# Graph network kernel: nodes over 128 partitions of 98 rows instead of 112 of 112, with the dense matrix in contiguous pieces

## The chip, the core and the metric

The kernel runs on one core of one Trainium2 chip, as one program. The metric is the device time of one execution in microseconds (us). Engines are named as the profile names them: PE (TensorE, with PEld for its weight loads), DVE (VectorE), ACT (ScalarE), POOL (GpSimd) and SP (SyncE).

## The reference

There are 12500 nodes with 48 features, and 412500 edges sorted by destination (200000 random ones in both directions, and a loop at each node), all float32.

```python
h = relu(layernorm(x));  x = x + relu(segment_sum(edge_weight * (h @ w)[src], dst) + b)
h = relu(layernorm(x));  x = x + segment_sum(edge_weight * h[src], dst)
h = relu(layernorm(x));  x = x + A(A(h)),   A(h) = segment_sum(edge_weight * h[src], dst)
h = relu(layernorm(x));  x = x + (1 + eps) * h + segment_sum(relu(h[src] + edge_attr), dst)
```

So there are four weighted sums over the edges with the same weights and ends, and one sum with features of the edges.

## The kernel before, in words

**Where nodes lie.** Node n lies on partition n // 112, as row n % 112 of that partition, in `x_sb` and `h_sb`, both [112, 112, 48] (`Q` = 112 partitions, `T` = 112 rows). `h_rows` in DRAM holds h by node. `acc` [48, 12608] holds the sums with features on partitions and nodes along the row.

**Gathered edges.** Edges come in groups of 1024, four to a round, 101 rounds. For a group POOL issues eight indirect DMAs (`gather`, L546), each of which fetches 128 rows of 192 B from `h_rows`. DVE makes one-hot columns times the weight (L557), PE multiplies (eight matmuls of 64 columns, L572), and DVE adds the window of 64 destinations into `acc` (L585). Four groups are in flight (`RING`). The gather of a group waits for `multiplied` of the same slot one round before.

**Dense edges.** The first 64 rounds of edges are not gathered in the weighted sums. They are added up once into two dense matrices in DRAM (`dense0`, `dense1`) with source node by destination node, as 18 blocks each of 224 destinations (`WIDE`). A block has 14 pieces (`PIECES`); a piece holds, for each partition, 8 source rows (`LOW`) by 224 destinations, 1792 floats. In DRAM a partition's 14 pieces of a block lie one behind the other, and within a piece the eight source rows of one destination are neighbours. So one load of a piece (L696, SP's queue, 784 KB, seven slots in `arena`) takes 112 stretches of 7168 B, 100352 B apart, and PE's moving operand for one source row (`piece[:, l, :]`, L705) has a step of 8 floats. `multiply_block` (L708) makes for each piece eight matmuls of 48 x 224, which put even `l` into PSUM partitions 0 to 47 and odd `l` into 64 to 111 of one bank; each float32 matmul is two records in the trace. DVE adds both halves into `acc` (L720). `multiply_both` (L724) lays one block beside one round of gathered edges: three or four pieces, then one group, four times.

**Order of the program.** `prepare` loads and turns the edge lists; for the two dense groups DVE works out each edge's place in the matrix (L302 to L318) by shift and mask. Then come `update` and sum in turn. `update` turns `acc` back to nodes on partitions (one transpose or matmul for each of 112 rows, `column`, step 112, L388), adds, norms in two halves on DVE and ACT, and stores h to `h_rows` (L490) in two halves. The first sum (`building_sum`) also builds the matrices: SP fills them with zeros (L901, 252 DMAs of 1568 KB), POOL gathers 19 rounds, then scatters the edges with 2048 indirect DMAs that add 128 numbers each (L838), the first 1024 after the first matrix is zero, while PE takes the first matrix's 18 blocks by themselves; then 18 rounds of gathers run beside the second matrix's 18 blocks. The next three sums (`dense_sum`) run 36 blocks beside 36 rounds, and one round more. The last sum (`edge_sum` with features) gathers all 101 rounds, with `edge_attr` loaded by SP (L651).

Of the kernel before, what the change touches and what calls it, by code (L numbers as in the profile page):

```python
# [5 lines left out]
def gnn_kernel(nc, x, src, dst, edge_attr, edge_weight, weight, bias, eps, out):  # L6
# [44 lines left out]
    LAST_P, LAST_T = divmod(N, T)  # L51
    LAST_P16 = LAST_P // 16 * 16
    ACC = NP + WINDOW
# [24 lines left out]
    h_tiles = h_dram.rearrange("(p t) d -> p t d", t=T)  # L78
    dense = [nc.dram_tensor(f"dense{g}", [TILES * SOURCE_LINES * PIECE, 1], fp32).ap()
             for g in range(DENSE_GROUPS)]  # L80
    dense_fills = [m.rearrange("(t p a f) o -> t a p (f o)", t=TILES, p=Q, a=FILLS) for m in dense]
    dense_pieces = [m.rearrange("(t p b f) o -> t b p (f o)", t=TILES, p=Q, b=PIECES) for m in dense]

    ctx = ExitStack()
    with ctx:
# [27 lines left out]
        arena = sb("arena", [P, SLOTS * PIECE])  # L113
        scratch = arena[0:Q, 0:T * D].rearrange("p (t d) -> p t d", d=D)
        pieces = arena[:, :].rearrange("p (b f) -> p b f", b=SLOTS)
# [12 lines left out]
        def prepare():  # L128
# [15 lines left out]
            assert cut[0] <= SLOTS * PIECE  # L144
# [17 lines left out]
            with nc.Block() as block:  # L162
# [50 lines left out]
                @block.scalar  # L213
                def _(act):
                    act.dma_start(w_sb[:, :], weight).then_inc(small_loaded, 16)
                    act.dma_start(bias_sb[:, :], bias.rearrange("(a d) -> a d", a=1)
                                  .to_broadcast([P, D])).then_inc(small_loaded, 16)
                    act.dma_start(eps_sb[:, :], eps.rearrange("(a d) -> a d", a=1)
                                  .to_broadcast([P, 1])).then_inc(small_loaded, 16)
                    act.wait_ge(x_pad_set, 1)  # L220
                    for p0, p1 in ((0, LAST_P16), (LAST_P16, LAST_P)):
                        act.dma_start(x_sb[p0:p1, :, :], x[p0 * T:p1 * T, :]
                                      .rearrange("(p t) d -> p t d", t=T)).then_inc(x_loaded, 16)
                    act.dma_start(x_sb[LAST_P:LAST_P + 1, 0:LAST_T, :], x[LAST_P * T:N, :]
                                  .rearrange("(p t) d -> p t d", p=1)).then_inc(x_loaded, 16)
# [10 lines left out]
                    act.wait_ge(x_loaded, 48)  # L236
# [26 lines left out]
                def _(dve):  # L263
# [10 lines left out]
                    for g in range(GROUPS):  # L274
# [24 lines left out]
                        if g < DENSE_GROUPS:  # L299
# [10 lines left out]
                            step(dve.tensor_scalar(high, raw_src, LOW_BITS, None, ALU.logical_shift_right))  # L310
# [59 lines left out]
        def update(kind, first=False):  # L370
# [3 lines left out]
            cuts = [T * i // PARTS for i in range(PARTS + 1)]  # L374
# [3 lines left out]
            with nc.Block() as block:  # L378
                if not first:
                    @block.tensor  # L380
                    def _(pe):

                        for i, (t0, t1) in enumerate(tiles):
                            if i >= 4:
                                pe.wait_ge(acc_used, i - 3)
                            for t in range(t0, t1):
                                turned = banks[4 + i % 4][0:Q, (t - t0) * D:(t - t0 + 1) * D]
                                column = acc[:, t:t + (Q - 1) * T + 1:T]  # L388
                                if kind == "project":
# [95 lines left out]
                def _(sp):  # L485
                    for part in range(PARTS):
                        c0, c1 = cuts[part], cuts[part + 1]
                        sp.wait_ge(rows_ready, part + 1)
                        if kind != "last":
                            sp.dma_start(h_tiles[:, c0:c1, :], h_sb[:, c0:c1, :]).then_inc(rows_stored, 16)  # L490
                        else:
                            for p0, p1 in ((0, LAST_P16), (LAST_P16, LAST_P)):
                                sp.dma_start(out[p0 * T:p1 * T, :].rearrange("(p t) d -> p t d", t=T)
                                             [:, c0:c1, :], x_sb[p0:p1, c0:c1, :]).then_inc(rows_stored, 16)
                            c1 = min(c1, LAST_T)
                            sp.dma_start(out[LAST_P * T:N, :].rearrange("(p t) d -> p t d", p=1)
                                         [:, c0:c1, :], x_sb[LAST_P:LAST_P + 1, c0:c1, :]).then_inc(rows_stored, 16)
                    sp.wait_ge(rows_stored, 16 * PARTS * (3 if kind == "last" else 1))
# [199 lines left out]
        def multiply_block(pe, u, b0, b1):  # L698
# [303 lines left out]
```

## Time and profile before

| | |
|---|---|
| median of 3 runs | 15549.84 us |
| lowest and highest run | 15476.67 and 15642.49 us |
| span of the profiled execution | 15537.9 us |
| PE busy | 8050.8 us, 52% |
| POOL busy | 10892.9 us, 70% |
| DVE busy | 2540.0 us, 16% |
| read from HBM and written | 1901.01 MB and 420.11 MB |

The profile is of one execution, and gives its span; its time is that span and what lies around it, which the profile does not give, and the runs stand about 12 us above the span in their median. Busy times are sums over the records of an engine. Matmul records are pipelined and their ends are modelled, so the distance from start to start says more than the length of one. The granted clock is a share of 2.4 GHz: 1.00 is that level, 0.50 is 1.2 GHz.

### The profile page before, as it was taken

Reading aid. Unit: us, or ns where it says so; the run is one execution under the profiler, and the core shown is the slowest. Engines: PE = TensorE matmul, PEld = TensorE weight load, DVE = VectorE, ACT = ScalarE, POOL = GpSimd, SP = SyncE. Lnnn points to the kernel's source line nnn. Section 1 sums busy time; section 2 is a strip of 40 time slices with the busy share of each in tenths; the row PEclk is TensorE's granted clock in tenths of the full one; section 3 lists DMA queues with packets and bytes.
Section 4 is the critical chain, followed back from the end, with each engine's and each line's share of the span. In section 5 each row is a group of like instructions: output and inputs, shape, how many; then the busy total and the mean of one; then the engine's idle time right before and its main releaser. Section 6 shows DMA issues by size and latency. Waiting matters only on the chain. (4 is left out here: it accounts for less than half of the span.)

```text
span 15537.9 us, 155669 instructions
## 1 busy us (share of the span) xinstructions
PE 8050.8 (52%) x48972; PEld 4696.0 (30%) x48972; DVE 2540.0 (16%) x10021; ACT 617.1 (4%) x3422; POOL 10892.9 (70%) x10045
## 2 busy tenths in 40 slices
PE   1100000333447989999899998999921111111112
PEld 1100000111113555555455554555521111111111
DVE  4200000000001121111211112111122222222222
ACT  0000000000000000000000000000000000000000
POOL 5777888788887646666566666666667777777776
PEclk5555555666678989999999999999955555555555
DMA  7999222544557869888788898999811111111111
GB/s 235 313 289 269 0 0 0 102 87 87 100 103 184 245 185 252 245 245 244 200 248 245 244 245 208 241 243 250 245 39 38 38 39 38 38 38 39 38 38 39
DMA packets 901978, 2322.55 MB, mean 149 GB/s; under 512 B 465937, under 2 KB 645244, under 8 KB 872246
## 3 DMA queue, kind: packets, MB, share of 16 engines
q1 hardware_dynamic: 351541, 2121.99, 47.3%
q0 software_dynamic: 549888, 197.51, 11.4%
q10 hardware_dynamic: 496, 2.43, 0.1%
q8 instruction: 22, 0.36, 0.0%
q14 instruction: 31, 0.25, 0.0%
HBM read 1901.01 MB, written 420.11 MB: 149 GB/s over the span
## 5 line engine op out<-in xcount | busy, mean ns | idle before, releaser
L546 POOL DMA_INDIRECT rows<-h_rows,src_idx x7968 | 7637.7, 959 | 3611.5 <-issue 3504.2
L708 PE MATMUL bank<-arena,h_sb 112*48 112x224 f32 x32256 | 6655.0, 583 | 3250.1 <-DMA arena<-dense 2123.4
L708 PEld LDWEIGHTS bank<-arena,h_sb 112*48 112x48 f32 x32256 | 3253.8, 141 | 6246.4 <-issue 4026.8
L838 POOL DMA_INDIRECT dense<-place_w_now,place_now x2048 | 3189.6, 1557 | 749.4 <-issue 612.2
L572 PE MATMUL bank<-select,rows 128*48 128x64 f32 x15936 | 1480.5, 266 | 4121.2 <-DVE acc L585 2432.1
L572 PEld LDWEIGHTS bank<-select,rows 128*48 128x48 f32 x15936 | 1383.6, 161 | 4474.4 <-issue 4233.7
L557 DVE TENSOR_SCALAR select<-iota_now,dst_w 128x64 f32<-128x64 f32 x7968 | 1740.2, 313 | 123.5 <-issue 88.7
L585 DVE TENSOR_TENSOR acc<-acc,bank 48x64 f32 x996 | 213.2, 214 | 4591.8 <-PE bank L572 3781.4
L638 DVE TENSOR_TENSOR rows<-rows,arena 128x384 f32<-128x384 f32 x404 | 227.8, 564 | 2793.4 <-DMA rows<-h_rows,src_idx 2768.5
L527 ACT ACTIVATE src_idx<-edge_ends 128x8 int32 (+1 forms) x996 | 200.8, 202 | 10683.9 <-DVE select L557 5610.7
L850 DVE TENSOR_SCALAR place_now<-place 128x32 int32 (+1 forms) x64 | 13.0, 203 | 3724.7 <-DMA dense<-place_w_now,place_now 3724.7
L720 DVE TENSOR_TENSOR acc<-acc,bank 48x224 f32 x288 | 111.0, 385 | 1672.3 <-PE bank L708 1663.9
L609 ACT ACTIVATE rows<-rows 128x384 f32<-128x384 f32 x404 | 211.0, 522 | 3821.9 <-DVE rows L638 3821.9
L531 ACT ACTIVATE dst_w<-edge_w 128x8 f32 (+1 forms) x996 | 199.6, 200 | 0.2 <-issue 0.2
L529 ACT ACTIVATE dst_w<-edge_ends 128x8 f32 (+1 forms) x996 | 194.8, 196 | 0.2 <-issue 0.2
L404 POOL MEMSET acc<- 48x12608 f32 x4 | 42.4, 10599 | 82.4 <-PE bank L390 42.5
L400 POOL COPY iota_now<-iota 128x64 f32<-128x64 f32 x5 | 1.2, 235 | 92.2 <-POOLq L958 44.4
L392 PE MATMUL bank<-ident,acc 48*112 48x48 f32 x448 | 45.2, 293 | 25.1 <-PEq L755 11.6
L392 PEld LDWEIGHTS bank<-ident,acc 48*112 48x112 f32 x448 | 44.1, 191 | 26.4 <-issue 15.7
L178 POOL MEMSET arena<- 128x1024 int32 x1 | 1.0, 952 | 65.2 <-DVEq L319 65.2
L390 PE MATMUL bank<-w_sb,acc 48*112 48x48 f32 x224 | 42.8, 386 | 5.9 <-PEq L958 5.9
L390 PEld LDWEIGHTS bank<-w_sb,acc 48*112 48x112 f32 x224 | 42.7, 280 | 6.1 <-issue 6.1
(86 smaller groups left out, 356.6 us busy)
## 6 DMA issues: line engine op xcount, KB each, us to landing
arena<-dense SPq DMA_DIRECT2D x2016, 784.0 KB
dense<-arena SPq DMA_DIRECT2D x252, 1568.0 KB, 10.8
rows<-h_rows,src_idx POOLq DMA_INDIRECT x7968
arena<-edge_attr SPq DMA_DIRECT2D x402, 192.0 KB, 2.4
dense<-place_w_now,place_now POOLq DMA_INDIRECT x2048, 3.0
h_rows<-h_sb SPq DMA_DIRECT2D x10, 1176.0 KB
x_sb<-x ACTq DMA_DIRECT2D x1, 2016.0 KB
out<-x_sb SPq DMA_DIRECT2D x2, 1008.0 KB
```

The source lines that it names most:

```text
L527: act.activation(src_idx[:, r, :], edge_ends[:, s, 1, :].rearrange("p s j -> p (s j)"), ACT.Copy).then_inc(idx_staged, 1)
L529: act.activation(dst_w[:, r, 0, :], edge_ends[:, s, 0, :].rearrange("p s j -> p (s j)"), ACT.Copy).then_inc(dst_staged, 1)
L531: act.activation(dst_w[:, r, 1, :], edge_w[:, s, :].rearrange("p s j -> p (s j)"), ACT.Copy).then_inc(dst_staged, 1)
L546: pool.indirect_dma_start(rows[:, r, j, :], None, h_dram[:, :], bass.IndirectOffsetOnAxis(ap=src_idx[:, r, j:j + 1], axis=0),).then_inc(ga ...
L557: last = dve.tensor_scalar(select[:, r % SELECTS, j, :], iota_now[:, :], dst_w[:, r, 0, j:j + 1], dst_w[:, r, 1, j:j + 1] if weighted else ...
L572: last = pe.matmul(banks[r][0:D, 0:WINDOW], rows[:, r, j, :], select[:, r % SELECTS, j, :], start=(j == 0), stop=(j == CHUNKS - 1))
L585: dve.tensor_tensor(window, window, banks[r][0:D, 0:WINDOW], ALU.add).then_inc(added, 1)
L609: act.activation(rows[:, r, :, :], rows[:, r, :, :], ACT.Relu)\
L638: dve.tensor_tensor(rows[:, r, :, :], rows[:, r, :, :], features[:, r, :, :], ALU.add).then_inc(summed, 1)
L708: last = pe.matmul(banks[4][half:half + D, 0:WIDE], h_sb[:, b * LOW + l, :], piece[:, l, :], start=(b == 0 and l < 2), stop=(b == PIECES - ...
L720: dve.tensor_tensor(part, part, banks[4][64 * half:64 * half + D, 0:WIDE], ALU.add)\
L838: pool.indirect_dma_start(dense[g][:, :], bass.IndirectOffsetOnAxis(ap=place_now[:, k, m, q:q + 1], axis=0), place_w_now[:, k, m, q:q + 1] ...
```

## The change

Node n now lies on partition (n % 896) // 7, in block n // 896, as row n % 7 of it: `Q` = 128 partitions, 14 blocks of seven rows, `T` = 98. A piece of the dense matrix has 7 source rows by 224 destinations for each of 128 partitions, 6272 B, the source row outside and the destination inside. The 128 partitions of a piece lie one behind the other in DRAM, as do those of a fill. A fill and a piece hold as many bytes as before, and the matrices are as large. `x`, `out` and `h_rows` are moved in runs of seven rows (1344 B), the last block of 852 nodes apart from the others. The shift and mask by 8 become a multiplication by 1/7 with two corrections.

```diff
-    LOW_BITS = 3
-    LOW = 1 << LOW_BITS
+    LOW = 7
     PIECES = 14
     T = PIECES * LOW
     Q = -(-N // T)
+    BLOCK = Q * LOW
...
-    h_tiles = h_dram.rearrange("(p t) d -> p t d", t=T)
+    h_tiles = h_dram.rearrange("(b p l) d -> p b l d", b=PIECES, l=LOW)
...
-    dense_fills = [m.rearrange("(t p a f) o -> t a p (f o)", t=TILES, p=Q, a=FILLS) for m in dense]
-    dense_pieces = [m.rearrange("(t p b f) o -> t b p (f o)", t=TILES, p=Q, b=PIECES) for m in dense]
+    dense_fills = [m.rearrange("(t a p f) o -> t a p (f o)", t=TILES, p=Q, a=FILLS) for m in dense]
+    dense_pieces = [m.rearrange("(t b p f) o -> t b p (f o)", t=TILES, p=Q, b=PIECES) for m in dense]
...
-                            step(dve.tensor_scalar(high, raw_src, LOW_BITS, None, ALU.logical_shift_right))
+                            step(dve.tensor_scalar(high, raw_src, 1.0 / LOW, None, ALU.mult))
+                            step(dve.scalar_tensor_tensor(low, high, -float(LOW), raw_src, ALU.mult, ALU.add))
+                            step(dve.tensor_scalar(apart, low, 0.0, None, ALU.is_lt))
+                            step(dve.tensor_tensor(high, high, apart, ALU.subtract))
+                            step(dve.scalar_tensor_tensor(low, apart, float(LOW), low, ALU.mult, ALU.add))
...
-                            step(dve.tensor_scalar(low, raw_src, LOW - 1, None, ALU.bitwise_and))
-                            step(dve.scalar_tensor_tensor(low, over, float(LOW), low, ALU.mult, ALU.add))
+                            step(dve.scalar_tensor_tensor(low, low, float(WIDE), over, ALU.mult, ALU.add))
...
-                                column = acc[:, t:t + (Q - 1) * T + 1:T]
+                                n0 = t // LOW * BLOCK + t % LOW
+                                column = acc[:, n0:n0 + (Q - 1) * LOW + 1:LOW]
...
-                            sp.dma_start(h_tiles[:, c0:c1, :], h_sb[:, c0:c1, :]).then_inc(rows_stored, 16)
+                            sp.dma_start(h_tiles[:, b0:b1, :, :].rearrange("p b l d -> p b (l d)"),
+                                         h_sb[:, cuts[part]:cuts[part + 1], :]
+                                         .rearrange("p (b l) d -> p b (l d)", l=LOW)).then_inc(rows_stored, 16)
...
-                piece = pieces[0:Q, b % SLOTS, :].rearrange("p (n l) -> p l n", l=LOW)
+                piece = pieces[0:Q, b % SLOTS, :].rearrange("p (l n) -> p l n", l=LOW)
                 for l in range(LOW):
                     half = 64 * (l % 2)
```

The loads of `x` and the stores of `out` follow the same layout, with three DMAs for the last block.

## Rows read from the trace of the kernel before

**Rows 1.** Windows by stage: length, busy us by engine (records), clock, DMA share, GB/s

```profile
905.00:4841.00 3936.00, 821.20 (x4048) 341.19 (x4048) 36.76 (x182) 0.42 (x3) 3189.58 (x2048) 0.60 0.49 97
4841.00:5737.00 896.00, 882.39 (x5184) 493.22 (x5184) 163.19 (x668) 30.36 (x204) 544.65 (x576) 0.99 0.88 242
5817.00:7615.00 1798.00, 1771.51 (x10432) 994.89 (x10432) 338.38 (x1404) 65.13 (x441) 1120.11 (x1184) 0.99 0.89 241
9492.00:11306.00 1814.00, 1778.80 (x10432) 940.86 (x10432) 342.07 (x1404) 61.95 (x440) 1119.00 (x1184) 0.99 0.97 239
11358.00:15513.00 4155.00, 772.27 (x6464) 697.47 (x6464) 910.83 (x4040) 329.93 (x1610) 3155.17 (x3234) 0.50 0.17 38
```

**Rows 2.** Lines and SP's waits (us, times, longest), 6000-7400; L720, 5800-7616

```profile
L708 PE MATMUL bank<-arena,h_sb 112*48 112x224 f32 x6372 | 1315.9, 583 | 6.3 <-DVE acc L720 6.3
...
SPq L696 <- PE bank L708: 1169.3, 398, 4.0
...
L720 DVE TENSOR_TENSOR acc<-acc,bank x72: 378/386/391, 5872.6 to 7595.9; 48x224 f32 x72
```

**Rows 3.** Timeline of PE, 6523 to 6537 us: start, us, line, operation

```profile
6523.02 1.02 PE L572 MATMUL bank<-select,rows 128*48 128x64 f32 x15
6523.82 0.58 PE L708 MATMUL bank<-arena,h_sb 112*48 112x224 f32 x1
6523.88 0.22 PE L572 MATMUL bank<-select,rows 128*48 128x64 f32 x1
6523.93 13.09 PE L708 MATMUL bank<-arena,h_sb 112*48 112x224 f32 x63
```

**Rows 4.** Windows of L708 alone: PE and PEld busy (records), granted clock, DMA, GB/s

```profile
2898.50:2902.50 4.00, 4.00 (x22) 1.83 (x20) 0.50 1.03 280
6527.00:6531.00 4.00, 4.00 (x22) 2.33 (x20) 1.00 0.71 208
```

**Rows 5.** Timeline of PE in the last stage (granted clock 0.50)

```profile
12006.07 1.91 PE L572 MATMUL bank<-select,rows 128*48 128x64 f32 x16 [8.40 <-DVE acc L585]
```

**Rows 6.** L546 by stage: ns min/median/max, first and last start

```profile
L546 POOL DMA_INDIRECT rows<-h_rows,src_idx x608: 947/952/1134, 137.2 to 901.0; - x152
...
L546 POOL DMA_INDIRECT rows<-h_rows,src_idx x576: 939/945/1018, 4841.2 to 5694.5; - x192
...
L546 POOL DMA_INDIRECT rows<-h_rows,src_idx x1184: 939/945/1022, 5817.6 to 7605.7; - x198
...
L546 POOL DMA_INDIRECT rows<-h_rows,src_idx x1184: 939/945/1022, 7667.5 to 9456.3; - x198
...
L546 POOL DMA_INDIRECT rows<-h_rows,src_idx x1184: 939/945/996, 9492.5 to 11296.2; - x198
...
L546 POOL DMA_INDIRECT rows<-h_rows,src_idx x3232: 940/945/1330, 11358.3 to 15496.3; - x191
```

**Rows 7.** DMA of 5832-5862, 9550-10450, 6000-7400, and slices of 70-74 us

```profile
DMA packets 2002, 8.27 MB, mean 276 GB/s; under 512 B 544, under 2 KB 933, under 8 KB 2001
...
DMA packets 51199, 217.33 MB, mean 241 GB/s; under 512 B 13471, under 2 KB 22911, under 8 KB 51196
...
DMA packets 80511, 344.39 MB, mean 246 GB/s; under 512 B 21012, under 2 KB 35604, under 8 KB 80510
...
GB/s 0 0 0 0 0 0 0 287 41 0 164 123 246 82 328 205 164 328 164 328 246 492 369 410 492 328 492 410 328 492 369 410 410 410 369 410 451 246 205 246
```

**Rows 8.** Scatters, L838, and POOL's wait before the first

```profile
L838 POOL DMA_INDIRECT dense<-place_w_now,place_now x2048: 1555/1557/1634, 914.7 to 4839.3; - x187
...
  DMA dense<-arena: 12.8, 1
```

**Rows 9.** Lines of the whole span, and edge_attr's loads in the last stage

```profile
L448 DVE TENSOR_TENSOR h_sb<-x_sb,arena 112x2688 f32<-112x2688 f32 x8 | 23.7, 2958 | 0.3
...
L311 DVE SCALAR_TENSOR_TENSOR arena<-arena 128x1024 int32<-128x1024 int32 x2 | 2.5, 1226 | 0.1
...
arena<-edge_attr SPq DMA_DIRECT2D x98, 192.0 KB, 2.3
```

More of the change, by code:

```diff
@@ L49, in gnn_kernel @@
     Q = -(-N // T)
+    BLOCK = Q * LOW
     NP = Q * T
-    LAST_P, LAST_T = divmod(N, T)
+    LAST_B, LAST_ROWS = divmod(N, BLOCK)
+    LAST_P, LAST_L = divmod(LAST_ROWS, LOW)
     LAST_P16 = LAST_P // 16 * 16
+    assert Q == P and LAST_B == PIECES - 1 and LAST_P16 < LAST_P and LAST_L > 0
     ACC = NP + WINDOW
@@ L110, in gnn_kernel @@
         base_now = sb("base_now", [1, S], int32)
-        arena = sb("arena", [P, SLOTS * PIECE])
+        ARENA = max(SLOTS * PIECE, 12 * SUPER)
+        arena = sb("arena", [P, ARENA])
         scratch = arena[0:Q, 0:T * D].rearrange("p (t d) -> p t d", d=D)
-        pieces = arena[:, :].rearrange("p (b f) -> p b f", b=SLOTS)
+        pieces = arena[:, 0:SLOTS * PIECE].rearrange("p (b f) -> p b f", b=SLOTS)
         features = arena[:, 0:RING * CHUNKS * D].rearrange("p (r j d) -> p r j d", r=RING, j=CHUNKS)
@@ L143, in prepare @@
             ends = part(4)
-            assert cut[0] <= SLOTS * PIECE
+            assert cut[0] <= ARENA
             turned = [banks[i][:, 0:HALF * P].rearrange("p (j s) -> p j s", j=HALF) for i in range(2)]
@@ L235, in _ @@
                     act.wait_ge(small_loaded, 48)
-                    act.wait_ge(x_loaded, 48)
+                    act.wait_ge(x_loaded, 64)
                 @block.tensor
@@ L373, in update @@
             PARTS = 2
-            cuts = [T * i // PARTS for i in range(PARTS + 1)]
+            blocks = [PIECES * i // PARTS for i in range(PARTS + 1)]
+            cuts = [LOW * b for b in blocks]
             tiles = [(t, min(t + PER_BANK, cuts[i + 1])) for i in range(PARTS)
@@ L486, in _ @@
                     for part in range(PARTS):
-                        c0, c1 = cuts[part], cuts[part + 1]
+                        b0, b1 = blocks[part], blocks[part + 1]
+                        whole = min(b1, LAST_B)
                         sp.wait_ge(rows_ready, part + 1)
                         if kind != "last":
-                            sp.dma_start(h_tiles[:, c0:c1, :], h_sb[:, c0:c1, :]).then_inc(rows_stored, 16)
-                        else:
[L492 to L497, printed above, removed]
@@ L498, in _ @@
-                    sp.wait_ge(rows_stored, 16 * PARTS * (3 if kind == "last" else 1))
+                            sp.dma_start(h_tiles[:, b0:b1, :, :].rearrange("p b l d -> p b (l d)"),
+                                         h_sb[:, cuts[part]:cuts[part + 1], :]
+                                         .rearrange("p (b l) d -> p b (l d)", l=LOW)).then_inc(rows_stored, 16)
+                        else:
+                            sp.dma_start(out[b0 * BLOCK:whole * BLOCK, :]
+                                         .rearrange("(b p l) d -> p b (l d)", p=P, l=LOW),
+                                         x_sb[:, b0 * LOW:whole * LOW, :]
+                                         .rearrange("p (b l) d -> p b (l d)", l=LOW)).then_inc(rows_stored, 16)
@@ new lines, in _ @@
+                    if kind == "last":
+                        n0, t0 = LAST_B * BLOCK, LAST_B * LOW
+                        for p0, p1 in ((0, LAST_P16), (LAST_P16, LAST_P)):
+                            sp.dma_start(out[n0 + p0 * LOW:n0 + p1 * LOW, :].rearrange("(p l) d -> p l d", l=LOW),
+                                         x_sb[p0:p1, t0:T, :]).then_inc(rows_stored, 16)
+                        sp.dma_start(out[n0 + LAST_P * LOW:N, :].rearrange("(p l) d -> p l d", p=1),
+                                     x_sb[LAST_P:LAST_P + 1, t0:t0 + LAST_L, :]).then_inc(rows_stored, 16)
@@ L500, in update @@
+                    sp.wait_ge(rows_stored, 16 * (PARTS + (3 if kind == "last" else 0)))
             with nc.Block() as block:
```

12 lines of the change are left out of this document (8 added, 4 removed).

## The prediction

> **What bounds the kernel now.** I read the busy times by stage first. The 15537.9 us span falls into a build stage, three dense sums of about 1800 us each, and a last edge sum of 4155 us that uses neither the dense matrix nor its layout [rows 1]. In the dense sums, and in the 896 us that end the build stage, PE is busy 98 to 99% at a granted clock of 0.99, and DMA 0.87 to 0.97. A busy PE may still be waiting, so next come the waits: over 1400 us of the first sum, 6372 records of the dense matmul had 6.3 us of idle time before them, while SP waited 1169.3 us for PE to free a slot [rows 2]. PE is the bound and the loads are held back. One block takes (7595.9 - 5872.6) / 35 = 49.2 us, by the first and last of 72 adds, two a block [rows 2].
>
> What fills a block: the 63 records from 6523.93 come (13.09 - 0.58) / 62 = 202 ns apart [rows 3]. A block has 112 matmuls of two records: 224 x 0.202 = 45.2 us. The other 4.0 us are four groups of 16 edge matmuls (0.9 us each) and their joints.
>
> Two things about the 202 ns. First, it is two lanes. Even and odd `l` write different PSUM halves; a dense record starts at 6523.82 before the last edge record at 6523.88, and the edge records keep their pace [rows 3]. So each lane takes 404 ns a record. Second, the clock doesn't set it: 22 records in 4.0 us at granted clock 0.50, and 22 at 1.00 [rows 4]. The edge matmuls, whose moving operand is contiguous, do follow the clock: (1.91 - 0.31) / 15 = 107 ns for 64 columns at 0.50 [rows 5], (1.02 - 0.22) / 14 = 57 ns at 1.00 [rows 3]. Per column and lane that is 1.80 ns with a 32-byte step and 0.89 ns without. I take it that the step costs the difference.
>
> **What the change does to a block.** It has 14 x 7 = 98 matmuls in place of 112. Of the seven `l` of a piece four go to the even lane, which so keeps 56 matmuls, 112 records, as before; the odd lane falls from 56 to 42. What PE gains hangs on the record alone, unless a lane runs faster while the other rests. Bounds for PE:
> - contiguous records at 187 ns (half of 107 x 224 / 64) to 200 ns (57 x 224 / 64), lanes together: 112 x 0.187 to 0.200 + 4.0 = 25 to 26.4 us;
> - the same records, but the lanes taking turns: 196 x 0.187 to 0.200 + 4.0 = 40.7 to 43.2 us;
> - record unchanged at 404 ns in its lane: 112 x 0.404 + 4.0 = 49.2 us.
>
> I take one of the first two, by the edge records, the nearest contiguous rows.
>
> Then the gathers are late next. POOL issues 32 a round, each about 0.95 us and 0.30 us of issue, and one round runs beside each block. Where nothing holds POOL it needs (901.0 - 137.2) / 607 = 1.258 us each at the start and (15496.3 - 11358.3) / 3231 = 1.281 us in the last stage [rows 6]: 40.3 to 41.0 us a round. In the sums they now come every 1.51 us, paced by PE. I take 1.281, since DVE is busy beside them in the sums too.
>
> Loads: a block reads 14 x 784 KB = 11.24 MB, its gathers 32 x 128 x 192 B = 0.79 MB; 12.03 MB in 41.0 us is 293 GB/s. With the present rows a full queue gave 276 GB/s at the start of the first sum and 241 in the first half of the third, against 246 in the steady first sum, where PE held it [rows 7]. Neither is enough. But loads of the form that the pieces will have, 128 partitions from one contiguous stretch, stood at 328 to 492 GB/s in the 0.1 us slices from 72.1 to 73.7 us [rows 7], if only for two 512 KB loads. I take 293 or more as given; the bounds are 241 (49.9 us a block) and some 400 (30 us).
>
> On this the Trainium skill's page "SBUF — State Buffer", section "Door 1", can be weighed: partitions share 16 ports, eight each, and 0 to 111 leave some ports half used but eight partitions on the others. By that rule the eight rows of a full port get an eighth shorter, and the 276 GB/s become 315, 38.2 us a block; by the burst, 30 us. Neither is above the gathers' 41.0.
>
> **The sum**, against the profiled execution (span 15537.9 us; the median of the runs shown, 15549.84, lies 12 above, and I put those 12 around the new span too):
> - Dense sums: 1183 gaps x 1.281 = 1515 us from first gather to last, against 1788.1, 1788.8 and 1803.7 [rows 6]: -273, -273, -288, together -834.
> - End of the build: 575 x 1.281 = 737 against 853.3 [rows 6], and the 42 us from the last gather to the stage's end (5694.5 to 5737), in which PE catches up, shrink to the 9 or so of the sums: -116 - 33 = -149.
> - The build up to 4841 us: 2048 scatters by POOL, 1.56 us each and unchanged in number [rows 8]. The fills hide behind POOL's gathers: the first scatter waited 12.8 us for them [rows 8]. Faster fills give at most these 12.8; fills priced by row (8 where 7 were, over 775 us) would cost 111. I take 0: bytes per DMA engine and per fill are the same.
> - Updates between the sums: wide DVE instructions of 56 columns x 48 go to 49, 2.96 us to 2.59 [rows 9]; eight in each of four updates, and the adds beside them: -15. The transposes: 98 with 128 columns of weights for 112 with 112, even. The five updates store h_rows in runs of 1344 B for 10752 B: at the pace of edge_attr's loads, runs of 1536 B, 192 KB in 2.3 us [rows 9], the second 1176 KB would take 14 us, at most +70 in all, and 0 at the least; a load that short is mostly latency, so I take +2.
> - Preparation: in each of two groups three wide DVE instructions become six, of at most 1.23 us [rows 9], on the chain that sets its end: 0 to +7, I take +7. The last stores are three more small issues: +2.
>
> Together -834 - 149 - 15 + 2 + 7 + 2 = -987: span 14551, time **14563**, which I round to 14560.
>
> **Rivals.**
> - *The loads bind.* For it: with the queue full the present rows gave no more than 276 GB/s, and the burst that speaks against it is 1 MB long [rows 7]. At 276 a block takes 43.6 us: 3 x 36 x 5.6 + 18 x 5.6 = 706 saved, 14840. At 241 nothing is saved. Chance 0.14, mostly near the former.
> - *The lanes take turns at the slow end*, 43.2 us a block: 126 x 6.0 = 756 saved, 14790. Against it: the edge records at 57 ns did not slow when a dense record began beside them [rows 3]. Chance 0.08.
> - *The record stays at 404 ns.* The step was not its cause, and the even lane has as many records as before: no gain in the blocks, 15545. For it: no row shows a dense record without the step. Against it: 1.80 beside 0.89 ns a column. Chance 0.07.
> - *The clock.* A PE done in 26 of 41 us rests between its groups. In the build stage with its long rests the mean granted clock was 0.60 [rows 1]. At 0.50 throughout the even lane would need 112 x 0.373 + 4 x 1.9 = 49.4 us a block: 126 x 0.2 = 25 us more, 15570. Against it: a PE that falls behind works without rest, and then the clock was 0.99 [rows 1]. Chance 0.04. The Trainium skill's "TensorE: Matmul & The Clock Gate", section "Loop structure matters more than you think", warns of just this, waits for DMA between the matmuls that let the clock fall. By that rule alone the gain would be lost; the trace shows it only in stages where PE is busy a fifth of the time or less [rows 1].
> - *The other side: a load is priced by its row.* Each DMA engine handles 8 rows of 6272 B a piece in place of 7 of 7168 B. If a row costs the same whatever its length, the rates with a full queue fall by 7/8: 276 to 241 (49.9 us a block, +0.7 x 126 = +88) and 241 to 211 (57.0 us, +980). It decides from 244 GB/s down, where 12.03 MB take longer than 49.2 us. For it: nothing in the rows shows long rows at two lengths. Against it: the burst of 4 KB rows, shorter still, was faster. Chance 0.05, about 15640 to 16530.
>
> That leaves 0.62 for the forecast.
>
> **Range and chances.** The forecast's own range: gathers at 1.258 us save another 1183 x 3 x 0.023 + 13 = 95, fills 13: 14450 below; joints between POOL and PE that are both nearly full may cost 1 us a block, 14690 above. To hold eight in ten I take in the loads at 276 and the lanes in turn, and some way towards a lower rate: **14440 to 14960**. Outside lie the unchanged record, the clock, row prices and the slow loads. One per cent, 155 us, is about what a measurement of this kernel can tell, its runs reaching from 15477 to 15642. Faster: 0.62 + 0.08 + 0.14 of the loads' case = 0.84. Within 1%: 0.07 + 0.04 = 0.11. Slower: 0.05.
>
> **What would show it.** Right: L708 records some 95 to 100 ns apart in the mean or PE idle with gathers as releaser; L546 every 1.25 to 1.29 us through the sums; adds of L720 every 40 to 42 us; DMA near 290 GB/s with a share well under 0.9. Wrong: L708 idle before `arena<-dense` in the sums and DMA share at 1 (loads); L720 still every 49 us with PE unbroken and 196 records a block (record or lane); granted clock under 0.9 in the sums (clock); L720 over 49.2 us with DMA at 1 (rows).

## The result, and the profile after

The changed kernel takes 14304.94 us (median of four runs, 14302.17 to 14305.72) against 15546.2 us (four runs, 15476.67 to 15642.49): ratio 0.9206, 95% interval 0.9162 to 0.9251. The span of its profiled execution is 14303.9 us, 1234 less than before, where I had put 987. The time is below the range that I gave.

The windows by stage, as in [rows 1] (length; busy us of PE, PEld, DVE, ACT and POOL, each with its records; granted clock, DMA share, GB/s):

```profile
905.00:4767.00 3862.00, 429.27 (x3544) 287.30 (x3544) 36.34 (x181) 0.43 (x3) 3187.25 (x2048) 0.56 0.42 81
4767.00:5495.00 728.00, 533.58 (x4680) 411.69 (x4680) 160.91 (x667) 30.36 (x204) 544.30 (x577) 0.85 0.84 297
5578.00:7066.00 1488.00, 1068.93 (x9424) 828.12 (x9424) 337.35 (x1404) 65.28 (x443) 1117.86 (x1184) 0.84 0.82 292
...
8630.00:10118.00 1488.00, 1075.86 (x9424) 831.71 (x9424) 337.00 (x1404) 61.72 (x438) 1117.83 (x1184) 0.84 0.82 292
10170.00:14280.00 4110.00, 772.28 (x6464) 697.57 (x6464) 910.80 (x4031) 329.38 (x1604) 3112.25 (x3232) 0.50 0.21 39
```

A dense sum went from about 1800 to 1488 us. PE is busy 1069 of the 1488, where it had been busy 1772 of 1798. Its records fell only from 10432 to 9424, so it is the length of a record that fell. Which engine took over is read from the gathers, as in [rows 6] (L567 is the line that was L546; duration ns min/median/max, first and last start):

```profile
L567 POOL DMA_INDIRECT rows<-h_rows,src_idx x576: 940/944/1020, 4767.6 to 5485.9; - x192
...
L567 POOL DMA_INDIRECT rows<-h_rows,src_idx x1184: 940/944/1005, 5578.8 to 7056.3; - x198
...
L567 POOL DMA_INDIRECT rows<-h_rows,src_idx x1184: 940/944/1022, 7115.3 to 8592.6; - x198
...
L567 POOL DMA_INDIRECT rows<-h_rows,src_idx x1184: 940/944/1013, 8630.3 to 10107.7; - x198
...
L567 POOL DMA_INDIRECT rows<-h_rows,src_idx x3232: 940/944/1333, 10167.3 to 14264.5; - x191
```

Four stretches have one pace: (7056.3 - 5578.8) / 1183 = 1.249 us a gather, 0.944 of duration and 0.305 of issue. The groups of lines in 6000 to 7000 us (busy and mean, then idle time before and its releasers) tell the same, against [rows 2]:

```profile
L567 POOL DMA_INDIRECT rows<-h_rows,src_idx x801 | 756.2, 944 | 244.2 <-issue 236.2 <-ACT src_idx L548 5.2 <-PE bank L593 2.7
L729 PE MATMUL bank<-arena,h_sb 128*48 128x224 f32 x4906 | 623.1, 386 | 3.6 <-DVE acc L741 3.6
...
L593 PE MATMUL bank<-select,rows 128*48 128x64 f32 x1600 | 148.9, 266 | 259.6 <-DMA rows<-h_rows,src_idx 259.4
```

and SP's waits in the same stretch, and the adds of the whole first sum (L741, two a block):

```profile
SPq L717 <- PE bank L729: 789.9, 350, 9.9
```

```profile
L741 DVE TENSOR_TENSOR acc<-acc,bank x72: 378/386/393, 5623.5 to 7020.3; 48x224 f32 x72
```

POOL waits for almost nothing (5.2 + 2.7 us in 1000) and so sets the pace. PE now waits, 259.4 us, and for gathered rows; its dense matmuls (L729, before L708) still never wait for a load, and SP still waits for PE to free a slot. A block takes (7020.3 - 5623.5) / 35 = 39.9 us, before 49.2: 32 gathers of 1.249 us are 40.0.

PE's timeline, as in [rows 3], shows one such turn:

```profile
6521.78 1.00 PE L593 MATMUL bank<-select,rows 128*48 128x64 f32 x15
6522.57 0.39 PE L729 MATMUL bank<-arena,h_sb 128*48 128x224 f32 x1
6522.62 0.22 PE L593 MATMUL bank<-select,rows 128*48 128x64 f32 x1
6522.67 4.70 PE L729 MATMUL bank<-arena,h_sb 128*48 128x224 f32 x41
6532.80 1.81 PE L593 MATMUL bank<-select,rows 128*48 128x64 f32 x15 [5.42 <-DMA rows<-h_rows,src_idx]
6534.30 0.61 PE L729 MATMUL bank<-arena,h_sb 128*48 128x224 f32 x1
```

The 42 records from 6522.57 are three pieces, 24 in the even lane and 18 in the odd one: (6527.37 - 0.39 - 6522.57) / 23 = 0.192 us a record in its lane, where it was 0.404. (By the starts of all records the commonest distance in a lane is 0.189 us, before 0.404; the joint with the edge records makes the rest.) Then PE rests 5.42 us for a gather, and what comes first after the rest is slower (15 edge records in 1.81 us for 1.00, a dense record shown with 0.61 for 0.39): the granted clock is 0.50 from 6532.8 to 6534.6 us, and was 1.00 before the rest.

The loads with a full queue (GB/s of forty slices, of the 30 us in which the first matrix begins to be read, then totals), against [rows 7]:

```profile
GB/s 226 385 410 393 410 410 393 393 393 385 385 382 351 385 402 385 385 402 393 377 393 360 393 402 377 402 385 393 385 385 377 377 402 393 379 385 402 402 368 385
DMA packets 3846, 11.54 MB, mean 385 GB/s; under 512 B 2009, under 2 KB 2009, under 8 KB 3844
```

And the build, against [rows 8]: all scatters (L859) and SP's issues of the fills (L922):

```profile
L859 POOL DMA_INDIRECT dense<-place_w_now,place_now x2048: 1554/1556/1633, 914.6 to 4765.8; - x187
```

```profile
L922 SPq DMA_DIRECT2D dense<-arena x252: 332/332/426, 142.6 to 1181.4; - x126
```

The last fill was issued at 1181.4 us, before at 1518.1: 252 x 1.606 MB in 1038.8 us are 389 GB/s, in 1378.2 they were 294.

**Where the 1234 us came from**, by first and last starts of POOL's gathers and scatters in the two traces:

| stretch | before | after | gain | predicted |
|---|---|---|---|---|
| three dense sums, first to last gather | 1788.1, 1788.8, 1803.7 | 1477.5, 1477.3, 1477.4 | 948 | 834 |
| end of the build, first to last gather, and the last window's add | 853.3 + 40.7 | 718.3 + 9.6 | 166 | 149 |
| first scatter to first gather behind the scatters | 3926.5 | 3853.0 | 74 | 0 |
| last sum, first to last gather | 4138.0 | 4097.2 | 41 | 0 |
| updates, preparation, end | | | 5 | 4 |

### The profile page after: what moved, and what is told of

It reads as the page before. It is cut to its first block and busy times, and to the rows that moved or that the text cites. A ratio compares the mean times of both kernels' runs of the same rounds, so it can differ in the third digit from the quotient of the medians.

```text
span 14303.9 us, 147419 instructions
## 1 busy us (share of the span) xinstructions
PE 5210.6 (36%) x44856; PEld 4125.3 (29%) x44856; DVE 2521.4 (18%) x10015; ACT 614.6 (4%) x3422; POOL 10842.3 (76%) x10045
## 3 DMA queue, kind: packets, MB, share of 16 engines
q1 hardware_dynamic: 397225, 2121.99, 39.2%
## 5 line engine op out<-in xcount | busy, mean ns | idle before, releaser
L567 POOL DMA_INDIRECT rows<-h_rows,src_idx x7968 | 7589.6, 953 | 2523.5 <-issue 2379.2
L729 PE MATMUL bank<-arena,h_sb 128*48 128x224 f32 x28224 | 3579.7, 387 | 3539.6 <-DMA arena<-dense 2096.9
L729 PEld LDWEIGHTS bank<-arena,h_sb 128*48 128x48 f32 x28224 | 2554.5, 134 | 4368.6 <-DMA arena<-dense 2120.4
L859 POOL DMA_INDIRECT dense<-place_w_now,place_now x2048 | 3187.6, 1556 | 675.8 <-issue 613.4
L593 PE MATMUL bank<-select,rows 128*48 128x64 f32 x15936 | 1686.2, 289 | 5437.2 <-DMA rows<-h_rows,src_idx 2062.8
L593 PEld LDWEIGHTS bank<-select,rows 128*48 128x48 f32 x15936 | 1528.2, 179 | 5688.2 <-issue 4821.9
L741 DVE TENSOR_TENSOR acc<-acc,bank 48x224 f32 x288 | 111.0, 386 | 893.1 <-PE bank L729 884.8
L405 PE MATMUL bank<-ident,acc 48*128 48x48 f32 x392 | 50.0, 320 | 19.6 <-PEq L776 11.4
L405 PEld LDWEIGHTS bank<-ident,acc 48*128 48x128 f32 x392 | 48.8, 218 | 20.9 <-issue 15.6
L403 PE MATMUL bank<-w_sb,acc 48*128 48x48 f32 x196 | 45.3, 426 | 6.7 <-PEq L979 6.7
L403 PEld LDWEIGHTS bank<-w_sb,acc 48*128 48x128 f32 x196 | 45.2, 322 | 6.9 <-issue 6.9
```

Of the source, the lines that this page charges most:

```text
L567: pool.indirect_dma_start(rows[:, r, j, :], None, h_dram[:, :], bass.IndirectOffsetOnAxis(ap=src_idx[:, r, j:j + 1], axis=0),).then_inc(ga ...
L593: last = pe.matmul(banks[r][0:D, 0:WINDOW], rows[:, r, j, :], select[:, r % SELECTS, j, :], start=(j == 0), stop=(j == CHUNKS - 1))
L729: last = pe.matmul(banks[4][half:half + D, 0:WIDE], h_sb[:, b * LOW + l, :], piece[:, l, :], start=(b == 0 and l < 2), stop=(b == PIECES - ...
L741: dve.tensor_tensor(part, part, banks[4][64 * half:64 * half + D, 0:WIDE], ALU.add)\
L859: pool.indirect_dma_start(dense[g][:, :], bass.IndirectOffsetOnAxis(ap=place_now[:, k, m, q:q + 1], axis=0), place_w_now[:, k, m, q:q + 1] ...
```

## The experiments

Each is the changed kernel with one edit, or the kernel before where it says so. "Pace" is the mean distance of two gathers in a sum, and 32 of them are a block.

**e1: the step put back.** The operand again has a step, of 7 floats; partitions, lanes and loads stay as changed.

```diff
-  step(dve.scalar_tensor_tensor(low, low, float(WIDE), over, ALU.mult, ALU.add))
+  step(dve.scalar_tensor_tensor(low, over, float(LOW), low, ALU.mult, ALU.add))
-  piece = pieces[0:Q, b % SLOTS, :].rearrange("p (l n) -> p l n", l=LOW)
+  piece = pieces[0:Q, b % SLOTS, :].rearrange("p (n l) -> p l n", l=LOW)
```

> The changed kernel with the seven source rows of a destination neighbours again, so that the moving operand has a step of 7 floats; partitions, whole pieces and fills as changed. Theory (the step sets the record): a lane's record goes from 189 back to about 404 ns, the even lane keeps 112 records a block, so 112 x 0.404 + 4 = 49.2 us a block and about 14305 + 126 x 9.0 = 15440 us. Rival A (the partitions or the whole pieces gave the gain): 40.2 us a block, 14305 us. Rival B (step, but the lanes share one stream, so that all 196 records count alike): 196 x 0.202 + 4 = 43.6 us a block, 14735 us.

15330.64 us, beside 15503.49 for the kernel before. The window of 900 us in the first sum, and the dense matmul's group in it:

```profile
6000.00:6900.00 900.00, 896.20 (x4792) 393.91 (x4791) 172.92 (x712) 33.41 (x225) 557.02 (x590) 1.00 0.76 246
```

```profile
L729 PE MATMUL bank<-arena,h_sb 128*48 128x224 f32 x3608 | 845.2, 580 | 3.8 <-DVE acc L741 3.8
```

PE is the bound again, busy 896 of 900 us at granted clock 1.00, with a pace of (7478.6 - 5705.0) / 1183 = 1.499 us, 48.0 us a block. Only the step differs, and a lane's records are 400 ns apart again. So the step is the price of a record. That the block hardly fell below the 49.2 of before, though it has 98 matmuls for 112, fits two lanes of which the even one kept its 56.

**e2: as e1, with the lanes made even.** The half is chosen by `b * LOW + l`, so that each lane gets 49 matmuls a block.

```diff
-  half = 64 * (l % 2)
+  at = b * LOW + l
+  half = 64 * (at % 2)
...
-  start=(b == 0 and l < 2), stop=(b == PIECES - 1 and l >= LOW - 2))
+  start=(at < 2), stop=(at >= PIECES * LOW - 2))
```

> The kernel with the step of 7 floats, and the PSUM half chosen by the row's number in the whole block instead of in its piece, so that both lanes get 49 of the 98 matmuls. Theory (each lane has its own pace): 98 records in a lane, 98 x 0.404 + 4 = 43.6 us a block, about 14735 us, where the uneven lanes gave 15440. Rival (the lanes share one stream): no difference between this kernel and the one with uneven lanes.

14647.43 us. The same window:

```profile
6000.00:6900.00 900.00, 895.38 (x5393) 552.07 (x5391) 192.36 (x797) 37.51 (x252) 628.29 (x664) 1.00 0.83 277
```

Pace 1.333 us, 42.7 us a block: 98 records of 0.400 in each lane are 39.2, and 3.5 of edges. PE is still busy throughout, but does more in the same time. A lane neither waits for the other nor speeds up when the other rests. With the contiguous operand the uneven lanes cost nothing, since PE isn't the bound.

**e3: the operand alone.** The kernel before (112 partitions, pieces and fills as they were), with the contiguous operand only.

```diff
-  step(dve.scalar_tensor_tensor(low, over, float(LOW), low, ALU.mult, ALU.add))
+  step(dve.scalar_tensor_tensor(low, low, float(WIDE), over, ALU.mult, ALU.add))
-  piece = pieces[0:Q, b % SLOTS, :].rearrange("p (n l) -> p l n", l=LOW)
+  piece = pieces[0:Q, b % SLOTS, :].rearrange("p (l n) -> p l n", l=LOW)
```

> The kernel before with the contiguous moving operand alone (place and operand view; 112 partitions, pieces 100352 B apart per partition as before). Theory (with the record at 189 ns the old loads bind): between 276 and 241 GB/s, 43.6 to 49.9 us a block, PE waiting for arena<-dense, 14840 to 15550 us. Rival (the operand is all of the gain in the sums, the loads keep up at 299 GB/s): 40.2 us a block by the gathers, about 14420 us, the rest of the gain being the build stage's 74 us and the last sum's 41.

15216.11 us. PE's timeline, the dense matmul's group and the window of 6100 to 7500 us:

```profile
6500.81 1.72 PE L708 MATMUL bank<-arena,h_sb 112*48 112x224 f32 x16 [1.31 <-DMA arena<-dense]
6504.08 1.72 PE L708 MATMUL bank<-arena,h_sb 112*48 112x224 f32 x16 [1.55 <-DMA arena<-dense]
```

```profile
L708 PE MATMUL bank<-arena,h_sb 112*48 112x224 f32 x7361 | 817.3, 365 | 465.0 <-DMA arena<-dense 462.7 <-DVE acc L720 1.4
```

```profile
6100.00:7500.00 1400.00, 934.86 (x9457) 586.35 (x9456) 302.93 (x1252) 58.91 (x396) 1004.29 (x1061) 0.98 1.04 282
```

A piece's 16 records take 1.72 us (eight in each lane: 7 x 0.189 + 0.39 = 1.71), and then PE waits for the next piece, 462.7 us of 1400, with the DMA engines full (share 1.04) at 282 GB/s. So the record has its 189 ns at 112 partitions too, and here my rival *the loads bind* holds. Its paces are 1.317, 1.366 and 1.434 us in the three sums. The sums gain 230, 172 and 107 us where the changed kernel gains 311, 312 and 326, and the second half of the scatters, beside which the first matrix is read, takes 2167 us for 1947.

**e4: pieces not in one stretch.** Back to a partition's 14 pieces one behind the other, as before, at 128 partitions. The places of the edges are left as they are, so matrix rows meet other nodes' features, and the sums are of other numbers at the same work.

```diff
-  dense_pieces = [m.rearrange("(t b p f) o -> t b p (f o)", ...
+  dense_pieces = [m.rearrange("(t p b f) o -> t b p (f o)", ...
```

> The changed kernel with each partition's 14 pieces of a block one behind the other in DRAM again (rows 87808 B apart); 128 partitions and the contiguous operand stay. Theory (spread rows slow the loads): 241 to 276 GB/s, 43.6 to 49.9 us a block, 14730 to 15520 us. Rival (the 128 partitions make the loads fast): 40.2 us a block, 14305 us, DMA share as in the changed kernel.

14311.55 us. The window shows no difference:

```profile
6000.00:6900.00 900.00, 665.87 (x5869) 516.04 (x5867) 204.24 (x846) 39.91 (x269) 680.30 (x721) 0.84 0.84 301
```

Whether the 128 stretches of a load lie one behind the other or 87808 B apart does not matter where gathers set the pace. Nor does it with a full queue. The 30 us in which this kernel begins to read its first matrix have 384 GB/s, for 385 in the changed kernel:

```profile
DMA packets 3843, 11.51 MB, mean 384 GB/s; under 512 B 2011, under 2 KB 2011, under 8 KB 3841
```

**e5: fills not in one stretch**, the same for the fills, at 128 partitions.

```diff
-  dense_fills = [m.rearrange("(t a p f) o -> t a p (f o)", ...
+  dense_fills = [m.rearrange("(t p a f) o -> t a p (f o)", ...
```

> The changed kernel with the fills' rows spread in DRAM as before (each partition's seven stretches one behind the other); the pieces stay whole. Theory (spread rows slow the fills, and fills beside the first half of the scatters hold these up): fills end near 1520 us instead of 1181, the first 1024 scatters take about 1977 us instead of 1912, 14370 us. Rival (128 partitions made the fills fast, or the fills do not hold the scatters): scatters 1912 us, 14305 us.

14339.24 us, beside 15530.5. I had thought the spread rows to be why the fills were slow before. They are not: the last fill is issued at 1182.5 us, and the scatters take as long as in the changed kernel (1909.7 us for the first 1024, which were 1912.4). The 34 us over the changed kernel come from the last sum, where nothing was touched: it takes 39 us more, 4135.9 for 4097.2 from first to last gather. What that sum's gathers meet is e7's question.

**e6: the kernel before, fills in one stretch.** The converse, at 112 partitions.

```diff
-  dense_fills = [m.rearrange("(t p a f) o -> t a p (f o)", ...
+  dense_fills = [m.rearrange("(t a p f) o -> t a p (f o)", ...
```

> The kernel before with each fill one contiguous stretch of DRAM (112 partitions, pieces as before). Theory: fills end near 1180 us instead of 1518, and the first 1024 scatters take about 1912 us instead of 1977; 65 us off the build stage, everything after it as before, some 15480 us. Rival (the partitions' number is what counts): fills to 1518 us, scatters 1977 us, 15546 us.

15590.65 us, beside 15530.5; SP's issues of the fills:

```profile
L901 SPq DMA_DIRECT2D dense<-arena x252: 316/316/421, 140.8 to 1593.0; - x126
```

The fills are no faster than in the kernel before, whose last was issued at 1518.1 us. With e5 this leaves the number of partitions, or the length of a row, which goes with it.

**e9: fills from 112 partitions.** The changed kernel, whose fills take the same bytes from 112 partitions, 14336 B of each for 12544; all else at 128.

```diff
-  dense_fills = [m.rearrange("(t a p f) o -> t a p (f o)", t=TILES, p=Q, a=FILLS) for m in dense]
+  dense_fills = [m.rearrange("(t a p f) o -> t a p (f o)", t=TILES, p=112, a=FILLS) for m in dense]
...
-  FILL = PIECES * PIECE // FILLS
+  FILL = PIECES * PIECE * Q // (FILLS * 112)
...
-  sp.dma_start(target[a, :, :], arena[0:Q, 0:FILL])
+  sp.dma_start(target[a, :, :], arena[0:112, 0:FILL])
```

> The changed kernel with its fills alone issued from 112 partitions of 14336 B again, each still one contiguous stretch; places, pieces and loads as changed. Theory (fills from 112 partitions are slow, and slow fills beside the first half of the scatters hold those up): fills end at 1518 to 1593 us, the first 1024 scatters take 1970 to 2045 us instead of 1912, the second half 1938 as before, 14365 to 14440 us. Rival (the build stage's gain comes from something else in the layout, such as the places that the scatters write): first half 1912 us, 14305 us.

14438.44 us. Fills and scatters:

```profile
L922 SPq DMA_DIRECT2D dense<-arena x252: 316/317/421, 143.1 to 1576.6; - x126
```

```profile
L859 POOL DMA_INDIRECT dense<-place_w_now,place_now x2048: 1554/1556/1633, 918.1 to 4892.8; - x187
its engine sat idle before it (us, times) until:
...
  DMA dense<-place_w_now,place_now: 169.5, 86
```

404.6 MB in 1433.5 us are 282 GB/s, and the kernel is 133 us longer (spans 14436.7 and 14303.9), nearly all of it in the first 1024 scatters (2036.1 us for 1912.4). The way is POOL's wait for the landing of its own earlier scatters, 169.5 us here; in the changed kernel, and then in the kernel before, it is

```profile
  DMA dense<-place_w_now,place_now: 51.7, 55
  DMA dense<-place_w_now,place_now: 124.4, 61
```

and the 73 us between those two are the 74 of the table. While fills run, a scatter lands late. In 1200 to 1600 us its landing (here, before, and in the changed kernel, whose fills are over by then) takes

```profile
DMA to landing us min/median/max: 3.0/10.8/16.5
DMA to landing us min/median/max: 2.9/8.2/11.8
DMA to landing us min/median/max: 2.9/3.0/3.6
```

So the fills did not hide behind POOL's gathers: their tail lay beside the scatters and held them.

**e8: 112 partitions, everything else as changed.** Pieces of 8 source rows, in whole stretches, with the contiguous operand.

```diff
-    LOW = 7
+    LOW = 8
-    assert Q == P and LAST_B == PIECES - 1 and LAST_P16 < LAST_P and LAST_L > 0
+    assert LAST_B == PIECES - 1 and LAST_P16 < LAST_P and LAST_L > 0
...
-                                         .rearrange("(b p l) d -> p b (l d)", p=P, l=LOW),
+                                         .rearrange("(b p l) d -> p b (l d)", p=Q, l=LOW),
```

> The changed kernel with 8 rows a piece on 112 partitions again (14 blocks of 896 nodes), pieces and fills whole contiguous stretches, operand contiguous: the number of partitions alone is undone. PE has 112 matmuls in even lanes, 112 records a lane as in the changed kernel. Theory (the rows' spread, not the number of partitions, slowed the loads): 40.2 us a block, about 14320 us, updates 13 us longer. Rival (112 partitions slow the loads to 241 to 276 GB/s): 43.6 to 49.9 us a block, 14730 to 15520 us.

15104.44 us. The dense matmul's group in 6100 to 7500 us, and that window:

```profile
L729 PE MATMUL bank<-arena,h_sb 112*48 112x224 f32 x6888 | 798.2, 377 | 487.7 <-DMA arena<-dense 486.4 <-DVE acc L741 0.4
```

```profile
6100.00:7500.00 1400.00, 911.46 (x8856) 571.14 (x8852) 283.17 (x1169) 54.82 (x369) 929.67 (x985) 0.95 1.04 265
```

The loads run at 265 GB/s with share 1.04, and PE waits for them as in e3. Whole stretches do not help 112 partitions, so of the layout only the 128 partitions are left to make the loads fast (a row is 7168 B here for 6272; that its length is not the cause is shown in the last section).

**e11: each piece by two DMAs**, over partitions 0 to 111 and 112 to 127, everything else as changed.

```diff
-  sp.dma_start(pieces[0:Q, b % SLOTS, :], source[b, :, :]).then_inc(piece_loaded[b % SLOTS], 16)
+  for p0, p1 in ((0, 112), (112, Q)):
+      sp.dma_start(pieces[p0:p1, b % SLOTS, :], source[b, p0:p1, :])\
+          .then_inc(piece_loaded[b % SLOTS], 16)
...
-  pe.wait_ge(piece_loaded[b % SLOTS], u * (16 * LOADS) + 16 * (b // SLOTS + 1))
+  pe.wait_ge(piece_loaded[b % SLOTS], u * (32 * LOADS) + 32 * (b // SLOTS + 1))
```

> The changed kernel with every piece loaded by two DMAs, partitions 0 to 111 and 112 to 127, into the same slot and the same bytes of DRAM. Theory A (a DMA over 112 partitions is itself slow, by how its rows are dealt to the DMA engines): the larger load keeps the 265 to 282 GB/s of the kernels with 112 partitions; PE waits for arena<-dense, 43 us a block or more, 14650 us or more. Theory B (what counts is that all 128 partitions are written evenly, by however many DMAs): 40.0 us a block, 14305 us, perhaps some 10 us more for twice the issues.

15231.21 us: one split of a DMA costs 926 us. The same group (L731 here) and window:

```profile
L731 PE MATMUL bank<-arena,h_sb 128*48 128x224 f32 x5964 | 731.1, 358 | 561.0 <-DMA arena<-dense 561.0
```

```profile
6100.00:7500.00 1400.00, 839.67 (x7900) 524.38 (x7900) 281.16 (x1160) 54.40 (x366) 918.91 (x974) 1.00 1.04 262
```

The bytes, rows and places are those of the changed kernel; the loads fall to 262 GB/s with the engines full, and a block takes 45 us (paces 1.420, 1.398, 1.420). So it isn't enough that all 128 partitions are written: the loads were fast only where one DMA covered them all. Twice as many issues are not what binds, since the DMA engines are full and a row of the same 6272 B takes 382 ns in the median of its packets, where it took 255 in the changed kernel's full queue. Which of the two DMAs slows the rows, the one over 112 partitions or the one over 16 beside it, this run does not separate; e8, which has no second one, is as slow.

**e7: the last sum's add without a second operand in SBUF.** In the last sum POOL works alone with DVE, and yet its gathers come slower than in the dense sums, at 1.268 us. POOL's timeline in that sum of the changed kernel, and DVE's beside it:

```profile
11001.06 0.94 POOL L567 DMA_INDIRECT rows<-h_rows,src_idx  x1 [0.30 <-issue]
11002.31 1.28 POOL L567 DMA_INDIRECT rows<-h_rows,src_idx  x1 [0.30 <-issue]
11003.90 0.99 POOL L567 DMA_INDIRECT rows<-h_rows,src_idx  x1 [0.30 <-issue]
...
11002.22 0.56 DVE L659 TENSOR_TENSOR rows<-rows,arena 128x384 f32<-128x384 f32 x1 [7.69 <-DMA rows<-h_rows,src_idx]
```

Of the 3232 gathers 166 take over 1.05 us (319 before), and all of them lie beside this add of 384 floats, which reads `rows` and the features. In e7 the second operand is zeros in a bank of PSUM, and the features are loaded but not added.

```diff
+  nothing = banks[7][:, 0:CHUNKS * D].rearrange("p (j d) -> p j d", j=CHUNKS)
...
-  dve.tensor_tensor(rows[:, r, :, :], rows[:, r, :, :], features[:, r, :, :],
+  dve.tensor_tensor(rows[:, r, :, :], rows[:, r, :, :], nothing,
```

> The changed kernel, in whose last sum DVE adds zeros from PSUM to the gathered rows instead of the edge features from SBUF; the features are loaded but left out of the sum. Theory (a DVE instruction that reads two SBUF operands beside a gather lengthens the gather's instruction on POOL): no gather over 1.05 us, the 3232 gathers 1.249 us apart instead of 1.268, the last sum about 60 us shorter, 14245 us. Rival (the long gathers come from the loads of features or from the rounds' drift): some 166 long gathers still, 14305 us.

14255.09 us. No gather is long, the pace is 1.250 us, and the last sum's gathers take 4040.3 us for 4097.2. So the add lengthens gathers, by up to 0.39 us. Which ones, the eleven profiles with this add show alike: just those that begin some 45 ns or more after an add has begun and while it runs. No other is over 1.05 us, not even one in which an add begins (115 in the changed kernel). A long gather is held for the add: in the changed kernel and before each of them ends 0.81 to 0.83 us after the add's end, wherever it began. The Trainium skill's "SBUF — State Buffer", section "Who interferes with whom", states the rule: a VectorE instruction with two inputs in SBUF contends with a GpSimd instruction that reads SBUF. The trace agrees: all 166 and 319 long gathers, which read their indices from SBUF, began while such an add ran.

**e10: the features by way of PSUM.** A version to use: ACT copies the features into PSUM banks 4 to 7, free in this stage, and DVE adds from there.

```diff
+  act.wait_ge(features_loaded[r], i * 16 + 16)
+  act.activation(moved(r), features[:, r, :, :], ACT.Copy).then_inc(features_moved, 1)
...
-  dve.wait_ge(features_loaded[r], i * 16 + 16)
-  dve.tensor_tensor(rows[:, r, :, :], rows[:, r, :, :], features[:, r, :, :],
+  dve.wait_ge(features_moved, i * RING + (r + 1))
+  dve.tensor_tensor(rows[:, r, :, :], rows[:, r, :, :], moved(r),
```

> The changed kernel, whole, with the edge features of the last sum moved by ACT into four free PSUM banks, from which DVE adds them to the gathered rows, so that its add reads one operand from SBUF. Theory (the add with two SBUF operands was what lengthened gathers): no gather over 1.05 us, gathers 1.25 us apart in the last sum, about 50 us less: 14255 us. Rival (ACT's extra 404 copies of some 0.5 us come on the path of the messages and cost what the gathers gain): 14305 us or more.

14246.39 us (four runs, 14246.28 to 14247.06), ratio to the kernel before 0.9171, interval 0.9146 to 0.9197. The gathers of its last sum:

```profile
L568 POOL DMA_INDIRECT rows<-h_rows,src_idx x3232: 940/944/1008, 10169.2 to 14204.8; - x191
```

The pace is (14204.8 - 10169.2) / 3231 = 1.249 us, that of the dense sums. ACT's copies lie beside other work and cost nothing. This is 58.6 us under the changed kernel's median.

## Why the prediction was right or wrong

What bound the kernel, and what came next, were as forecast. The time fell below the range because terms of the sum were wrong: the price of a gather, the fills at nothing, and the last sum taken as unchanged.

**Right: PE bound, and by the step of its operand.** Both readings of the 202 ns hold: it is two lanes (e2), and at granted clock 1.00 the step doubles a record (e1, and e3 at 112 partitions). My 187 to 200 ns is 189 in the trace. The Trainium skill's "Advanced Engine Details and Errata", section "SBUF Cachelines", says that accesses need two hits on a 16-byte line for full speed; with steps of 28 and 32 B each float lies in another line. The trace agrees, 400 and 404 ns against 189.

**Right: the gathers are late next.** POOL sets the dense sums, and the loads and PE lie under it.

**Wrong by 114 and 17 us: 1.281 us a gather.** This is the step that failed most: the pace is 1.249 us. I had 1.258 and 1.281 and took the larger "since DVE is busy beside them in the sums too". But not every DVE instruction lengthens a gather. In the last stage it was the add with both inputs in SBUF, which the dense sums don't have (their adds read PSUM); their pace is 1.249: 3 x 1183 x 0.032 = 114 in the sums, and 575 x 0.032 = 18 in the build, less 2 at the last window's add, where 33 were put and 31 came. The lower price, 1.258, would have been 0.009 too high as well (37 us over all four stretches), and it made the range's lower end; it is from the first gathers, which took 0.952 us for 0.944, and why they did stays open.

**Wrong by 74 us: the fills at nothing.** "Bytes per DMA engine and per fill are the same" was true and did not set the rate: 112 partitions gave 279 to 294 GB/s, 128 give 389 (e9 against the changed kernel: 282 against 389). And the 12.8 us before the first scatter, which the range took as their most, were not all that they could give: that wait is only for the first matrix's fills, and the second's went on beside the scatters until 1518 us.

**41 us in the last sum.** I took it as unchanged. Its gain is a change in how many gathers are lengthened, 319 to 166: what the 3232 gathers take over 0.944 us each adds up to 103 us before and 62 after, and the 41 between are the gain. By e7's rule the number hangs on where the add begins. It waits for a gather to land, and in the median it began 1.12 us after the start of POOL's latest gather before and 1.18 after, where the next gather comes at about 1.25. A shift of this size moves many of those next gathers across the 45 ns. In the four profiles with nodes on 112 partitions and this add (before, e3, e6, e8) that number is 232 to 319, in the seven with 128 it is 166 to 290, six of them at most 200. So it leans with the layout, but e5, in which nothing of the last sum differs, gave back 39 of the 41 us. What shifts the add stays open.

**The rivals.** *The loads bind* fell for the changed kernel: 385 GB/s with a full queue where it needs 301. It is what e3, e8 and e11 show. A block's price was near mine (276 GB/s were to give 43.6 us; e3's three sums gave 42.1, 43.7 and 45.9), the time was not, 15216 us for 14840: there the second half of the scatters took 220 us longer beside the loads, a term that I didn't have. The estimate that I made by the Trainium skill's "SBUF — State Buffer", section "Door 1", was 315 GB/s; the trace gives 385, so the ports that 112 partitions leave half used are not the whole price. *The record stays* and *the lanes take turns* fell by e1 and by the timeline. *A load is priced by its row* fell: rows became shorter and the rate rose. *The clock* came in part: the granted clock in the sums is 0.84 to 0.85 for 0.99, and PE's first matmuls after a rest run at the lower level (the 15 edge records in 1.81 us above). So its premise was true and its loss was not: a PE that is busy 1069 of 1488 us can be slow for a part of them. The sign that I gave for it, a granted clock under 0.9, appeared without a loss.

**Small terms.** Updates, preparation and end gave 5 together for 4. The 12 us around the span are nearer 2 (14305.72 for 14303.9); that the median of the runs shown stood 12 above was the spread of the kernel before.

**What each part is worth.** The operand alone is 15216 (e3), partitions and whole pieces without it 15331 (e1), both 14305. Alone, the first runs into the loads and the second leaves PE the bound; the gain needs both.

## What to carry to other kernels

When a bound is taken away, look for the pace of the next one in a stretch without side effects, and ask of each instruction beside it whether it can lengthen it; two prices from two stages are a question and not a range to choose in. Give large DMAs all 128 partitions, without a split: at 112, or at 112 and 16, they were a quarter to a third slower with a full queue, and the layout in DRAM made no difference. A float32 moving operand with a step of 28 or 32 B costs PE twice at granted clock 1.00, and lanes in different PSUM halves are priced each by itself.

## What the runs showed of the hardware that was not expected

A DMA over 112 partitions was slow in every kernel here. With a full queue loads ran at 282 (e3), 265 (e8) and 262 GB/s (e11, where only the split differs), against 385; fills at 279 to 294 against 389. In the loads the DMA engines were full (share 1.04), so each row cost more: 400 ns (e3) and 433 ns (e8) in the median for 7168 B, against 255 for 6272 B. The length of a row is not the cause. Where the two stores of an update to `h_rows` follow each other at once, they took 7.8 us over 112 partitions in rows of 10752 B (before) and of 1536 B (e8), and 6.6 us over 128 (rows of 1344 B). How rows of such a DMA are dealt to the engines I did not see, and the cause stays open; so does why the third sum of the kernel before had a spell of 241 [rows 7].

The kernel before varied by 166 us over its four runs, the changed one by 3.5. Where fills came from 112 partitions, their last issue lay between 1518 and 1593 us in five profiles (before, e3, e6, e8, e9), and the first 1024 scatters took 1971 to 2044 us; in eight with 128 partitions these were 1181 to 1183 and 1910 to 1914. So a good part of the spread goes with those fills; why they vary was not tried.

The lower clock did not matter to a record with a step: 22 records in 4.0 us at either level [rows 4]. A contiguous one does follow it, 189 ns at 1.00 and 373 at 0.50.
